# Hybrid attention, Mamba and mixture-of-experts block on eight cores: work between the two scans reordered, chunk copies on engines, Pool products two steps later

**Profile.** One profiled execution on the slowest core, in us unless ns is written; L12 is line 12 of the kernel. 1 busy time (PEld: TensorE's weight loads), 2 busy tenths in 40 slices (PEclk: granted clock), 3 DMA queues, 4 the chain that ended last, 5 costly groups with the idle time before them and its releaser, 6 DMA issues.

```text
span 806.4 us, 6248 instructions; the slowest of 8 cores (801.9 to 806.4 us)
## 1 busy us (share of the span) xinstructions
PE 581.7 (72%) x1944; PEld 210.2 (26%) x1944; DVE 613.7 (76%) x587; ACT 410.7 (51%) x517; POOL 473.5 (59%) x270
## 2 busy tenths in 40 slices
PE   5956999926665565556794755665778777799998
PEld 2833443301111111111241211111122221244443
DVE  2498315979999889999539899999889989722443
ACT  4243647858464223242362595652667868063432
POOL 1693001218999979999400269999788868436000
PEclk9888999967786568697897856576688989999999
DMA  8000000143522775545003434424743433113532
GB/s 252 3 1 1 1 1 0 33 111 96 138 79 71 173 175 130 130 123 138 1 0 41 112 80 100 117 77 98 173 106 91 102 71 90 52 30 66 101 69 63
DMA packets 26706, 66.41 MB, mean 82 GB/s; under 512 B 3954, under 2 KB 5250, under 8 KB 26674
## 3 DMA queue, kind: packets, MB, share of 16 engines
q1 hardware_dynamic: 24370, 59.73, 30.8%
q10 hardware_dynamic: 2304, 6.29, 3.4%
HBM read 51.78 MB, written 1.64 MB: 66 GB/s over the span
## 4 chain that ended last, share of the span: by engine, by line
PE 21%; POOL 11%; issue 11%; DVE 10%; DMA 3%; ACT 1%; SPq 1%; ACTq 0%; POOLq 0%; DVEq 0%
POOL arena L1710 7%; PE ps L939 6%; PE ps L927 5%; DVE arena L1463 3%; PE ps L854 2%; DMA arena<-bc_dram 2%; DVE ps L1451 2%; PE ps L881 2%; DVE arena L1481 2%; DMA arena<-arena 2%; PE ps L775 1%; DVE arena L1380 1%; POOL arena L1684 1%; POOL arena L1691 1%; POOL arena L1682 1%
## 5 line engine op out<-in xcount | busy, mean ns | idle before, releaser
L1710 POOL TENSOR_TENSOR arena<-arena 128x1024 f32<-128x1024 f32 x126 | 293.9, 2353 | 80.5 <-DVE arena L1481 44.7
L854 PE MATMUL ps<-arena,sum_w 128*64 128x512 f32 x512 | 182.8, 854 | 79.7 <-POOL arena L1710 78.3
L1481 DVE TENSOR_TENSOR_SCAN arena<-arena,ps 128x1024 f32<-128x1024 f32 x85 | 189.8, 2269 | 0.6
L1169 ACT ACTIVATE arena<-arena,a_neg 128x1024 f32<-128x1024 f32 x119 | 132.9, 1142 | 103.5 <-DMA arena<-arena 44.4
L1435 DVE TENSOR_TENSOR ps<-arena,ps 128x1024 f32<-128x1024 f32 x85 | 99.6, 1212 | 8.1 <-DMA arena<-arena 8.1
L854 PEld LDWEIGHTS ps<-arena,sum_w 128*64 128x64 f32 x512 | 42.3, 180 | 178.8 <-POOL arena L1710 111.7
L1222 ACT ACTIVATE arena<-ps,vec 128x512 f32<-128x512 f32 x64 | 43.9, 688 | 85.5 <-PE ps L927 85.4
L828 PE MATMUL ps<-parts,sel_bc 96*64 96x512 bf16 x188 | 39.7, 513 | 66.0 <-DVE ps L1435 65.9
L1463 DVE TENSOR_TENSOR_SCAN arena<-arena,ps 128x512 f32<-128x512 f32 x68 | 80.9, 1228 | 0.0
L939 PE MATMUL ps<-arena,w 128*128 128x512 f32 x128 | 69.0, 629 | 0.0
L927 PE MATMUL ps<-x_in,w 128*128 128x512 f32 x128 | 68.9, 627 | 0.0
(11 more groups left out here) (166 smaller groups left out, 871.0 us busy)
## 6 DMA issues: line engine op xcount, KB each, us to landing
arena<-bc_dram SPq DMA_DIRECT2D x128, 256.0 KB, 4.3
arena<-arena SPq DMA_DIRECT2D x42, 256.0 KB, 3.9
w_head<-cw_dram SPq DMA_DIRECT2D x32, 256.0 KB, 4.6
x_in<-bc_dram ACTq DMA_DIRECT2D x18, 256.0 KB, 4.5
arena<-arena ACTq DMA_DIRECT2D x6, 256.0 KB, 3.1
x_in<-in_x SPq DMA_DIRECT2D x2, 512.0 KB, 6.6
w<-in_W SPq DMA_DIRECT2D x1, 1024.0 KB
out<-y SPq DMA_DIRECT2D x4, 256.0 KB, 3.8
```

The source lines that it names most:

```text
L854: mm = pe.matmul(ps[CG * i:CG * i + CG, Y_BANK + hf, :], sum_w[:], half(hb[:, unit(k, i) % NHB, :], hf), start=False, stop=(pr == PAIRS_S ...
L1169: act.activation(u_banks(i) if pool_makes(img, k, i) else da[:, unit(k, i) % NDA, :], dt[d][:, SPP * b + i, :], ACT.Exp, scale=a_neg[:, d, ...
L1481: dve.tensor_tensor_scan(hb[:, n % NHB, :], decay, drive, 0.0, ALU.mult, ALU.add).then_inc(h_scanned, 1)
L1710: pool.tensor_tensor(hb[:, n % NHB, :], hb[:, n % NHB, :], cb[:, k % NC, :], ALU.mult).then_inc(hc_ready, 1)
```

**Timings so far.**

| what | value |
|---|---|
| median of 3 runs | 806.99 us |
| profiled execution, its own time | 808.42 us |
| its span, slowest core (core 5) | 806.4 us |
| spans of the 8 cores | 801.9 to 806.4 us |
| mean granted TensorE clock per core | 0.821 to 0.833 of full speed |
| busy, of the span: TensorE | 581.7 us (72%) |
| VectorE | 613.7 us (76%) |
| GpSimd | 473.5 us (59%) |
| ScalarE | 410.7 us (51%) |
| DMA queue 1 | 30.8% of 16 engines' span |

**Reference program.**

```python
x = _L0_conv_ref(x, ...)                     # window attention and MLP
t = _to_tokens(x)
t = t + _L1_attn_ref(_ln_t(t), ...)          # Mamba forwards and backwards, below
t = t + _L1_ffn_ref(_ln_t(t), ...)           # softmax router, top 2 of 8 experts
...
def _mamba(x, in_proj_w, conv_w, conv_b, x_proj_w, dt_proj_w, dt_proj_b, A_log, Dvec, out_proj_w):
    xs, z = jnp.split(x @ in_proj_w.T, 2, axis=-1)
    ...
    xs = jax.nn.silu(xs)                     # after a causal convolution of 4 taps, 256 channels
    dbc = xs @ x_proj_w.T
    dt = jax.nn.softplus(dbc[..., :DT_RANK] @ dt_proj_w.T + dt_proj_b)
    Bm = dbc[..., DT_RANK:DT_RANK + D_STATE]
    Cm = dbc[..., DT_RANK + D_STATE:]
    dA = jnp.exp(dt[..., None] * A)          # 16 states per channel
    dBu = dt[..., None] * Bm[:, :, None, :] * xs[..., None]
    _, hs = jax.lax.associative_scan(combine, (dA, dBu), axis=1)
    y = jnp.einsum('blds,bls->bld', hs, Cm) + xs * Dvec
    y = y * jax.nn.silu(z)
    return y @ out_proj_w.T
```

**Modification.** Four things are done.

- Between the scans, "project 0" and "conv 0" of image 1 move ahead of "ln5 rstd" of image 0; the router's "logits" of image 0 go behind "convolved 1" of image 1 and its "gate rows" behind "softplus". The waits of `dt_proj` follow (the layer norm's output instead of the finished router).
- The first dt chunk is copied between the partition halves by three ScalarE copies and the first u chunk by two VectorE copies and one GpSimd copy, in place of DMAs. This is so for both images; all other chunks are still copied by DMA, and the counts of the semaphores `dup` begin one chunk later.
- GpSimd makes products from step 17 instead of step 15 (8 of them instead of 9).
- Where the scan of image 1 runs in halves and a new block of channels opens (steps 16 and 24), TensorE sums the second half of the states one step later than the first.

```diff
 NHB, NDA, NC = 6, 4, 2
-THIRDS_AT, POOL_FROM = 10, 15
+THIRDS_AT, POOL_FROM = 10, 17
 E_SCAN, E_SLAG = 15, 2
...
 PRE = ["project 0", "gates 0", "conv 0", "project 1", "conv 1",
-       "convolved 0", "gates 1", "x_proj 0", "dt 0", "convolved 1", "softplus", "x_proj 1", "dt 1", "scan begins"]
-LAST = ["convolved 0", "x_proj 0", "dt 0", "convolved 1", "softplus", "x_proj 1", "dt 1", "scan begins"]
+       "convolved 0", "gates 1", "x_proj 0", "dt 0", "convolved 1", "softplus", "x_proj 1", "u copies", "dt 1", "scan begins"]
+LAST = ["convolved 0", "x_proj 0", "dt 0", "convolved 1", "softplus", "x_proj 1", "u copies", "dt 1", "scan begins"]
...
-    between = [("ln3 centered", 1), ("ln3 rstd", 1), ("out_proj", 0), ("ln5 centered", 0), ("ln5 rstd", 0),
-               ("project 0", 1), ("logits", 0), ("gates 0", 1), ("gates 1", 1), ("gate rows", 0), ("conv 0", 1)]
+    between = [("ln3 centered", 1), ("ln3 rstd", 1), ("out_proj", 0), ("project 0", 1), ("ln5 centered", 0), ("conv 0", 1),
+               ("ln5 rstd", 0), ("gates 0", 1), ("gates 1", 1)]
     order += [(st, img, 0) for st, img in between]
...
         order += [(st, 1, 0)]
+        if st == "convolved 1":
+            order += [("logits", 0, 0)]
+        if st == "softplus":
+            order += [("gate rows", 0, 0)]
     order += [("scan", 1, k) for k in range(STEPS + 1)]
...
         DUPS = 3 * 16
-        dup = [sem(f"dup_{hf}", DIRS * BLK * DUPS) for hf in range(HALVES)]
+        dup = [sem(f"dup_{hf}", (DIRS * BLK - 1) * DUPS) for hf in range(HALVES)]
+        dt_copied, u_copied = sem("dt_copied", 3), sem("u_copied", 3)
         bc_stored = sem("bc_stored", 16 * DIRS)
...
             cols = slice(HALF * hf, HALF * hf + HALF)
-            before = DUPS * (BLK * d + b)
-            if img or d or b:
+            before = DUPS * (BLK * d + b - 1)
+            if img or before:
...
             cols = slice(HALF * hf, HALF * hf + HALF)
-            queue.wait_ge(dup[hf], signal(dup[hf], img, DUPS * (BLK * d + b) + 32))
+            queue.wait_ge(dup[hf], signal(dup[hf], img, DUPS * (BLK * d + b - 1) + 32))
             own = dt_u[d][:, :, 2 * b, cols]
...
                 c_load(img, 0)
-                double_first(sp, img, 0)
-                double_second(sp, img, 0)
                 bc_store(img, 1)
-                sp.wait_ge(dup[1], signal(dup[1], img, DUPS))
                 c_load(img, 1)
...
-                            pe.wait_ge(cwt_ready, signal(cwt_ready, img))
+                            pe.wait_ge(xm_ready, signal(xm_ready, img))
                             if c == 3:
...
                             pe.wait_ge(sp_raw, signal(sp_raw, img, CHUNKS))
+                            if img:
+                                pe.wait_ge(cwt_ready, signal(cwt_ready, img))
                         pe.matmul(ps[:, dt_bank(img, d, c), :], dt_t[96:96 + RANK, d, b, :], half(dtr[d], hf)[96:96 + RANK, :],
...
-            def open_sum(img, k):
+            def open_sum(img, k, halves):
...
                     pe.wait_ge(yz_ready, signal(yz_ready, img, k // PAIRS_S))
-                for hf in range(HALVES):
+                for hf in halves:
                     pe.matmul(ps[:, Y_BANK + hf, :], skip[:, d, b, :], half(xc[d][:, b, :], hf), start=True, stop=False)
-            def sum_states(img, k):
+            def sum_states(img, k, halves=range(HALVES)):
                 _, _, pr = at_step(k)
                 if pr == 0:
-                    open_sum(img, k)
+                    open_sum(img, k, halves)
                 if k == STEPS - 1:
...
                     pe.wait_ge(hc_ready, signal(hc_ready, img, SPP * (k + 1)))
-                for hf in range(HALVES):
+                for hf in halves:
                     for i in range(SPP):
...
                                        start=False, stop=(pr == PAIRS_S - 1))
-                mm.then_inc(y_summed, 1)
+                if hf == HALVES - 1:
+                    mm.then_inc(y_summed, 1)
             def scan_begins(img, k):
...
             def scan(img, k):
+                parted = [j for j in (k - 1, k - 2) if halved(img, j) and at_step(j)[2] == 0]
                 if halved(img, k) and k < STEPS:
                     spread_half(img, k, 1)
+                if k - 2 in parted:
+                    sum_states(img, k - 2, (1,))
                 if in_scan(img, k):
...
                 if k >= 1:
-                    sum_states(img, k - 1)
+                    sum_states(img, k - 1, (0,) if k - 1 in parted else range(HALVES))
                 if in_scan(img, k - E_SLAG):
...
             def decays(img, k):
                 d, b, pr = at_step(k)
-                if pr == 0:
+                if k == 0:
+                    act.wait_ge(dt_copied, signal(dt_copied, img, 3))
+                elif pr == 0:
                     for hf in range(HALVES):
-                        act.wait_ge(dup[hf], signal(dup[hf], img, DUPS * (BLK * d + b + 1)))
+                        act.wait_ge(dup[hf], signal(dup[hf], img, DUPS * (BLK * d + b)))
                 for i in range(SPP):
...
             def scan_begins(img, k):
-                double_first(act, img, 1)
-                double_second(act, img, 1)
+                low, high = slice(0, CG), slice(CG, 2 * CG)
+                act.wait_ge(dt_ready, signal(dt_ready, img, HALVES))
+                act.activation(dt[0][low, 1, :], dt[0][high, 0, :], ACT.Copy).then_inc(dt_copied, 1)
+                act.activation(dt[0][high, 1, :], dt[0][high, 0, :], ACT.Copy).then_inc(dt_copied, 1)
+                act.wait_ge(dt_copied, signal(dt_copied, img, 2))
+                act.wait_ge(u_ready, signal(u_ready, img, HALVES))
+                act.activation(dt[0][high, 0, :], dt[0][low, 0, :], ACT.Copy).then_inc(dt_copied, 1)
                 act.wait_ge(a_done, 1)
...
+            def u_copies(img, k):
+                low, high = slice(0, CG), slice(CG, 2 * CG)
+                dve.wait_ge(u_ready, signal(u_ready, img, HALVES))
+                dve.tensor_copy(u[0][low, 1, :], u[0][high, 0, :]).then_inc(u_copied, 1)
+                dve.wait_ge(u_copied, signal(u_copied, img, 2))
+                dve.tensor_copy(u[0][high, 0, :], u[0][low, 0, :]).then_inc(u_copied, 1)
             def raw(d):
                 def stage(img, k):
...
             def product(img, k, i):
                 d, b, pr = at_step(k)
-                if pr == 0 and i == 0:
+                if k == 0 and i == 0:
+                    dve.wait_ge(u_copied, signal(u_copied, img, 3))
+                elif pr == 0 and i == 0:
                     for hf in range(HALVES):
-                        dve.wait_ge(dup[hf], signal(dup[hf], img, DUPS * (BLK * d + b + 1)))
+                        dve.wait_ge(dup[hf], signal(dup[hf], img, DUPS * (BLK * d + b)))
                 if i == 0:
...
                     for at in range(HALVES):
-                        dve.wait_ge(dup[at], signal(dup[at], img, DUPS * (BLK * d + b + 1)))
+                        dve.wait_ge(dup[at], signal(dup[at], img, DUPS * (BLK * d + b)))
                 if i == 0:
...
                       "fold mamba": fold_mamba, "ln3 rstd": ln3_rstd, "conv 0": conv(0), "conv 1": conv(1),
-                      "x_proj 0": remainders(0), "dt 0": raw(0), "softplus": softpluses, "x_proj 1": remainders(1), "dt 1": raw(1), "scan": scan, "out_proj": out_proj,
+                      "x_proj 0": remainders(0), "dt 0": raw(0), "softplus": softpluses, "u copies": u_copies, "x_proj 1": remainders(1), "dt 1": raw(1), "scan": scan, "out_proj": out_proj,
                       "ln5 rstd": ln5_rstd, "logits": gate, "gate rows": gate_rows, "hidden": hidden, "summed": summed}
...
+            def u_copies(img, k):
+                high = slice(CG, 2 * CG)
+                pool.wait_ge(u_ready, signal(u_ready, img, HALVES))
+                pool.tensor_copy(u[0][high, 1, :], u[0][high, 0, :]).then_inc(u_copied, 1)
+                pool.wait_ge(u_copied, signal(u_copied, img, 3))
             def log1p(img, k):
...
             stages = {"v": v, "softmax a": softmax_a, "softmax b": softmax_b, "ln3 rstd": ln3_rstd,
-                      "x_proj 0": middles, "scan": scan, "hidden": hidden}
+                      "x_proj 0": middles, "u copies": u_copies, "scan": scan, "hidden": hidden}
             for name, img, k in SCHEDULE:
```

**Predicted.** The prediction took VectorE to bound the kernel where the change acts. Its terms, 7.5 + 2 + 2 + 2 + 1 = 14.5 us, gave 792.5 us, between 787 and 800 us.

**Outcome.** The kernel needs nearly the same time, 0.43% less.

The changed kernel takes 805.38 us (median of 15 runs, 801.8 us the lowest) against 808.64 us for the kernel before in the same set. The ratio is 0.9957 with a 95% interval of 0.9943 to 0.9971: 3.5 us faster, a quarter of the 14.5 us forecast. In some executions of every kernel one die, or both, had a lower granted clock and took longer; the ratios and their intervals leave these out, the medians do not. The profiled execution took 803.83 us; its slowest core is core 2 with a span of 802.1 us.

The account below looks back on a forecast made before the run.

Parts of the forecast that it names:

- The gain of the reordering: Between the scans, with projection 0 of image 1 first: 7 to 8 us won, entered in the sum as 7.5 us.
- 12.9 us of idle time: VectorE's waits between the scans, 5.8 us ahead of ln5 products, 2.5 ahead of the router, 4.7 ahead of its rows.
- the gates that hold the second convolution: Image 1's gates done near 418 us, its second convolution held until about 421: a new wait of 4 to 5 us.
- start-up: Between the scans: about 1 us lost, taken off the 12.9 us of removed waits.
- The engine copies: At each scan's start: 4.0 and 4.1 us DMA waits replaced by some 2.1 us, gaining about 2 us per image.
- The later start of GpSimd's products: At step 15: VectorE's 3.8 us wait goes, it makes the product itself for 1.2 us, gaining about 2 us.
- The split sums: State sums at steps 16 and 24 of image 1's scan: a gain of 1 us at most.
- The strongest way to be slower: ScalarE's queue delays softplus and x_proj, second convolution waits over 15 us, time near 812 us; chance of slower 0.03.

**Why the prediction was wrong.**

The forecast was 792.5 us, 14.5 us less than before; the direction was right, the size was not. The measured kernel is 3.5 us faster (ratio 0.9957).

**Main cause: the wait of the second scan for the B/C stores, which the forecast put at nothing.** The forecast assumed that once VectorE's work between the scans ended earlier, the second scan would begin earlier. But the scan's state buffers take the place of the B and C rows of image 1, and it waits until those rows are stored to memory. SyncE issues the stores behind its wait for the finished router of image 0, and the change moved the router's rows from 424 to 446 us. The stores went out 24 and 13 us after their data were ready, and VectorE waited 4.3 to 7.4 us for the second one on all eight cores. With the router's DMAs issued behind the B/C stores and first C loads, and nothing else changed, the kernel took 800.55 us, a ratio to the kernel before of 0.9879 against 0.9957: 6.3 us. The stretch from the output projection's sums to the first scan of image 1 fell from 62.8 to 56.9 us. (A second set of the changed kernel gave 0.9972, so the gain may be up to 7.5 us.) The Trainium skill, "DMA: Bandwidth & Descriptors", section "Anatomy of one DMA — SWDGE (gpsimd) path", says that DMA engines do not wait on semaphores and that any such wait happens on the issuing sequencer before dispatch. For SyncE's queue the trace agrees: it stood 71.5 us on one wait for the router's rows, and the stores behind it went out only after it.

The router's end alone does not make the wait. On the slowest core SyncE was free of it at 447.2 us, the scan's products were done at 456.3 us, and the second store had landed at 463.6 us. From the first to the last of these times came the router's two row stores and three weight loads (4.3 us), 6.1 us until the first B/C store had landed, for which the same queue waited ahead of a C load, and 4.8 us for the second store. With the router's DMAs behind them the two stores landed in 1.9 us each. Nothing measured splits the 6.3 us between the late issue and the slow landing.

**The gain of the reordering was put too high.** The forecast took 12.9 us of idle time as removed, less 4 to 5 us for the gates that hold the second convolution and 1 us of start-up: 7 to 8 us. The two measured 5.60 and 1.75 us, and it left out the 1.74 us that VectorE now waits for the router's first matmuls, which run behind the dt projection, and 0.81 and 0.30 us for TensorE ahead of the scan. These new waits come to 10.2 us, so 2.7 of the 12.9 us are won. The 12.9 us were also those of one core: ahead of the router's rows four of the eight waited 2.97 us and not 4.67. Over the eight cores VectorE's waits from the output projection's sums to the scan add up to 13.5 us in the old order and 10.8 us in the new one with the queue free. With the queue free, the new order is worth 2.9 us (56.9 against 59.7 us with the old order and the rest of the change). With the queue held it costs 3.0 us: the old order with the rest of the change had a ratio of 0.9915, better than the changed kernel (0.9957, and 0.9972 in the second set).

**The engine copies were sized a little low.** The forecast gave 2 us per image. From the last remainder to the first products image 0 went from 7.99 to 5.61 us, 2.4 us less; in image 1, with the stages in the old order, the stretch from the sums to the scan went from 62.4 to 59.7 us, 2.7 us less. VectorE's two copies took 0.69 us each, and GpSimd's copy was not waited for.

**The later start of GpSimd's products did not give its 2 us in the trace.** The forecast counted the wait at step 15 as gone, less 1.2 us for the product, with next to nothing in its place. The wait of 3.8 us at step 15 turned into one of 3.2 us at step 17, where it had been 1.4 us, and VectorE has one product more. From the first products of image 0 to the output projection's sums the mean core takes 229.4 to 229.6 us with either start, and took 229.7 us before. The timed runs leave room for up to 2.6 us, and that stays open.

**The split sums were put too low.** The forecast gave them 1 us at most. With the sums of steps 16 and 24 whole and all else as in the changed kernel, the time was 808.4 us against 806.0 us on the same chip, and averaged over ten executions each the slowest core took 2.6 us more and the mean core 3.1 us. Where the first block of channels opens, VectorE waited 2.6 us with whole sums; with split sums 0.85 us on a core at a granted TensorE clock of 0.93, and 2.26 and 1.64 us on one at 0.74. Where the second opens it waited 2.5 us with whole sums, and neither of these two cores waited with split sums.

Put together for the mean core: 14.5 us, less 5.9 for the queue, less 4.6 for the reordering, less 1.7 for GpSimd's start, plus 1.1 for the copies, plus 2.2 for the split, gives 5.6. The mean core of the profiled executions gained 5.3 us (804.1 to 798.7). The time is that of the slowest core and gained 3.5 us; in both profiled executions of the changed kernel the slowest core was one with a long second scan (231.6 and 229.5 us). The strongest way to be slower, as the forecast had it, was ScalarE's in-order queue holding the second convolution for over 15 us; it held it for 5.6 us. The in-order queue that counted was SyncE's.

**What to carry to other kernels.**

When a stage is moved later, look at every in-order queue that waits for its result, the DMA issuer's too, and at what stands behind that wait: a DMA of another image can be the one that is delayed. Before a removed wait is booked as a gain, list all that the next stage waits for, buffers that must come free as well as data, and when each would be ready. The last of them sets the time; here it was the store of rows whose place the scan's states take. Read a change on all cores, since the time is that of the slowest: the split sums shortened the second scan from 230 us or more to about 226.6 us on six of eight cores, and the kernel by 2.6 us.

**What the runs showed of the hardware that was not expected.**

- The scan of image 1 has two lengths in the changed kernel, 226.0 to 228.5 us on twelve cores of two executions and 229.5 to 232.3 us on four. The four had a granted TensorE clock of 0.69 to 0.74 over 574 to 600 us, the twelve 0.80 to 0.93, though VectorE carries the scan. No run shows that the clock is the cause.
- A copy of 64 partitions x 1,024 float32 took 0.69 us on VectorE, 1.03 us on GpSimd and 1.05 us on ScalarE, while the 256 KB DMAs between partition halves took 3.9 us from issue to landing in the kernel before (the median of 42).
- The same 128 KB store of B and C rows landed 6.1 us and 4.8 us after issue in the changed kernel on its slowest core, right behind the router's row stores and three 256 KB loads, and 1.9 us after issue with those behind it. No run shows which of the DMAs ahead makes the difference.
- The head of the kernel, which the change does not touch, varied from 164.2 to 168.6 us between cores and executions. A single pair of slowest cores can't show a 2 us effect.
